# Attention stage with paired maxima and exponentials, regrouped score banks and moved value products

## The diff under test

One `tensor_reduce` takes the maxima of two heads and one activation the exponentials of two heads. The six banks are shared out anew: two pairs for scores, a single pair for transposed scores. The eight value products of a batch are put into other slots: none in slots 2 and 6, two in slots 3 and 7. The cast of a weight piece is split into three parts in slots 4, 5 and 7. The means of `ctx` move from slots ahead of the first batch to steps 0 to 7, ahead of the value rows in slot 4, in a part of `shared`, with a copy by VectorE; the two products behind them move to steps 9 and 11.

```diff
-        scores = ps("scores", [P, 3, 2 * D])
-        scores_t = ps("scores_t", [P, 3, 2 * D])
+        scores = ps("scores", [P, 2, 2, 2 * D])
+        scores_t = ps("scores_t", [P, 2, 2 * D])
...
-        def values_of(k, j):
-            return (k, 1 + j // 2, j % 2) if j < 6 else (k + 1, 0, j - 6)
+        def values_in(k, j):
+            if j < 2:
+                return [(k, 1, j)]
+            if j == 3:
+                return [(k, 2, st) for st in range(ST)]
+            if j in (4, 5):
+                return [(k, 3, j - 4)]
+            return [(k + 1, 0, st) for st in range(ST)] if j == 7 else []
+        def piece_parts(src, dst):
+            n = src.shape[1]
+            ends = [n * i // PIECE_PARTS for i in range(PIECE_PARTS + 1)]
+            return [(src[:, a:b], dst[:, a:b]) for a, b in zip(ends, ends[1:])]
...
             def score_waits(n, j):
-                if 16 * n + 2 * j >= 2:
-                    pe.wait_ge(s["max_done"], 16 * n + 2 * j - 1)
+                if 8 * n + j >= 2:
+                    pe.wait_ge(s["max_done"], 8 * n + j - 1)
...
             def turned_waits(n, j):
-                if 16 * n + 2 * j >= 2:
-                    pe.wait_ge(s["exp"], 16 * n + 2 * j - 1)
+                if 8 * n + j >= 1:
+                    pe.wait_ge(s["exp"], 8 * n + j)
...
+            def mean_products(k):
+                if 0 <= k < MEAN_STEPS:
...
+                    for e in range(2):
+                        b = 2 * k + e
+                        for c in range(C):
+                            pe.matmul(two_means[:, c, e:e + 1], context[:, b, c * P:(c + 1) * P], weight[:], start=True, stop=True)
...
             def step(k):
                 for j in range(8):
                     pairs(k, j)
-                    n, g, st = values_of(k, j)
-                    if on(n):
-                        values(n, g, st)
+                    if j == 4 and on(k + 1):
+                        value_rows(k + 1)
+                    for n, g, st in values_in(k, j):
+                        if on(n):
+                            values(n, g, st)
...
-            def exponent(n, u):
+            def exponents_of(n, i):
+                g, r = i // 2, (2 * i + 2) % 4
+                act.wait_ge(s["prob_mm"], 8 * n + i + 1)
...
+                act.activation(probs[:, (4 * n + g) % 3, r:r + 2], scores_t[:].rearrange("p e (s t) -> p e s t", s=ST),
                                ACT.Exp, scale=HD ** -0.5).then_inc(s["exp"], 1)
...
-                    if j == 4 and on(k + 6):
+                    if j == 1 and on(k + 6):
                         normalise(k + 6)
-                    if j == 5 and 1 <= k <= PIECES:
-                        i = k - 1
-                        for c, (src, dst, scale) in enumerate(weight_piece(dram, w, stage, i)[1]):
-                            act.wait_ge(s["piece_scaled"], cuts_before(i) + c + 1)
-                            act.activation(dst[0], src, ACT.Copy).then_inc(s["piece_high"], 1)
+                    if j in PART_SLOTS and 1 <= k <= PIECES:
+                        weights_high(k - 1, PART_SLOTS.index(j))
...
-            def maximum(n, u):
+            def pair_maxima(n, j):
+                g, r = divmod(2 * j, 4)
+                dve.wait_ge(s["score_mm"], 8 * n + j + 1)
...
+                dst = neg_max[:, n % 2].rearrange("p (r g s) -> p r g s", r=4, g=GROUPS)[:, r:r + 2, g]
+                dve.tensor_reduce(dst, scores[:, j % 2].rearrange("p e (s t) -> p e s t", s=ST),
                                   AX.X, ALU.max, negate=True).then_inc(s["max_done"], 1)
```

More of the change, by code:

```diff
@@ L37 @@
 PIECES = 10
+PIECE_PARTS = 3
+PART_SLOTS = (4, 5, 7)
+MEAN_STEPS = NB // 2
+MIDDLE_STEP, SUMMARY_STEP = 9, 11
 HIGH_LOW = ((0, 0), (0, 1), (1, 0))
@@ L161, in front_phase @@
                   "stats", "moments", "base", "rstd", "shift", "xn",
-                  "proj_turned", "proj_cols", "table_turned", "table_high", "table_low", "mean_mm", "mean_t", "summary", "summary_out",
+                  "proj_turned", "proj_cols", "table_turned", "table_high", "table_low", "mean_t", "summary", "summary_out",
                   "qk_mm", "part_high", "part_low", "parts_out", "stack_in", "score_mm", "max_done", "max_turned", "max_cut", "max_out", "max_in",
@@ L174, in front_phase @@
         flat = shared[:].rearrange("p a t -> p (a t)")
-        means = sums[:].rearrange("p g t -> p (g t)")
+        all_sums = sums[:].rearrange("p g t -> p (g t)")
+        two_means = shared[:, 1, 0:2 * C].rearrange("p (c e) -> p c e", c=C)
         turned_c = scores_t[:, 1, 0:C * EXPERTS].rearrange("p (c e) -> p c e", c=C)
-        table_cuts = [(scores_t[:, 2], [w["table_down"][:, a, 0] for a in range(2)]),
-                      (scores_t[:, 0], [w["table_down"][:, a, 1] for a in range(2)]),
-                      (turned_c, [w["centroids"][:, a] for a in range(2)])]
+        table_cuts = [(all_sums, [w["table_down"][:, a, 0] for a in range(2)]),
+                      (turned_c, [w["centroids"][:, a] for a in range(2)]),
+                      (scores_t[:, 0], [w["table_down"][:, a, 1] for a in range(2)])]
         cells = flat.rearrange("p (n x) -> p n x", x=16)
@@ L194, in turned_pair @@
             return (k, j + 4) if j < 4 else (k + 1, j - 4)
-        def values_of(k, j):
-            return (k, 1 + j // 2, j % 2) if j < 6 else (k + 1, 0, j - 6)
-        def mean_batches(k, j):
-            at = 8 * (k + 2) + j - 3
-            return range(2 * at, 2 * at + 2) if k < 0 and 0 <= at < NB // 2 else range(0)
+        def values_in(k, j):
[10 more added lines that the diff above has]
+            return [(src[:, a:b], dst[:, a:b]) for a, b in zip(ends, ends[1:])]
         def moves_until(i):
@@ L263, in step @@
                     else:
-                        sp.wait_ge(s["prob_mm"], 16 * (n - RING) + 16)
+                        sp.wait_ge(s["prob_mm"], 8 * (n - RING) + 8)
                     if n == 0:
@@ L282, in step @@
                     sp.dma_start(rows[0:EXPERTS, TABLE_K], dram["L0_ffn_centroids"]).then_inc(s["rows_in"], 16)
-                if k == LAST:
+                if k == SUMMARY_STEP + 2:
                     sp.wait_ge(s["summary"], 1)
@@ L323, in score @@
                 rows_of = slice(32 * r, 32 * r + MASK_ROW + 1)
-                mm = pe.matmul(scores[:, (16 * n + u) % 3, tt * D:(tt + 1) * D], stack[rows_of, n % RING, 0, g, tt * P:(tt + 1) * P],
+                mm = pe.matmul(scores[:, u // 2 % 2, u % 2, tt * D:(tt + 1) * D], stack[rows_of, n % RING, 0, g, tt * P:(tt + 1) * P],
                                stack[rows_of, n % RING, 1, g, :], start=True, stop=True)
-                if tt == ST - 1:
+                if u % 2 == 1 and tt == ST - 1:
                     mm.then_inc(s["score_mm"], 1)
@@ L339, in score_t @@
                 rows_of = slice(32 * r, 32 * r + MAX_ROW + 2)
-                mm = pe.matmul(scores_t[:, (16 * n + u) % 3, st * D:(st + 1) * D], stack[rows_of, n % RING, 1, g, st * P:(st + 1) * P],
+                mm = pe.matmul(scores_t[:, u % 2, st * D:(st + 1) * D], stack[rows_of, n % RING, 1, g, st * P:(st + 1) * P],
                                stack[rows_of, n % RING, 0, g, :], start=True, stop=True)
-                if st == ST - 1:
+                if u % 2 == 1 and st == ST - 1:
                     mm.then_inc(s["prob_mm"], 1)
@@ L362, in values @@
                 if st == 0:
-                    pe.wait_ge(s["exp"], 16 * n + 4 * g + 4)
+                    pe.wait_ge(s["exp"], 8 * n + 2 * g + 2)
                     if g == 0:
                         pe.wait_ge(s["v_done"], n + 1)
-                    if n == 0:
-                        pe.wait_ge(s["mean_t"], 1)
-                    elif g == 0:
+                    if g == 0 and n > 0:
                         pe.wait_ge(s["sums_evac"], n)
@@ L378, in maxima @@
             def maxima(n):
-                pe.wait_ge(s["max_done"], 16 * n + 16)
+                pe.wait_ge(s["max_done"], 8 * n + 8)
                 if n >= 2:
@@ L393, in value_rows @@
                     pe.wait_ge(s["x1"], n - 1)
+                mean_products(n - 1)
                 for st in range(ST):
@@ L396, in value_rows @@
                 mm.then_inc(s["v_mm"], 1)
+            def mean_products(k):
+                if 0 <= k < MEAN_STEPS:
+                    if k == 0:
+                        pe.wait_ge(s["weight"], 2)
+                    for e in range(2):
+                        b = 2 * k + e
+                        pe.wait_ge(s[f"ctx_in{b // CHUNK_B}"], 16)
+                        for c in range(C):
+                            pe.matmul(two_means[:, c, e:e + 1], context[:, b, c * P:(c + 1) * P], weight[:], start=True, stop=True)
+                if k == MIDDLE_STEP:
+                    pe.wait_ge(s["mean_t"], MEAN_STEPS)
+                    pe.wait_ge(s["proj_bias_in"], 32)
+                    pe.wait_ge(s["factors"], 2)
+                    for e in range(C):
```

(84 more changed lines are left out.)

## The computation

```python
q, k, v = Wq @ target + bq, Wk @ source + bk, Wv @ source + bv   # per batch, 16 heads of 8
dot = einsum('bhdt,bhds->bhts', q, k) / sqrt(8)                   # 256 x 256 per head
dot = mask * dot - (1 - mask) * 1e6
amap = softmax(dot, axis=-1) * mask
out = einsum('bhts,bhds->bhdt', amap, v)
x = x + out                 # then routed FFN, a decayed-sum block over ctx, a second FFN
```

## Baseline

| | before |
|---|---|
| median of 3 runs | 836.29 us (826.75 to 840.90) |
| profiled execution, its own time | 828.86 us |
| its span in the trace | 827.0 us |
| TensorE matmul busy | 701.7 us, 85% |
| VectorE busy | 553.0 us, 67% |
| ScalarE busy | 448.8 us, 54% |

### Its profile

How to read it: one execution, slowest core, us unless ns; L and a number is a source line. 1 busy time by engine, 2 the same in 40 slices (tenths; PEclk the granted TensorE clock), 3 DMA queues, 4 the chain that set the end, 5 groups by cost and what they waited for, 6 DMA issues and landing times.

```text
span 827.0 us, 14807 instructions
## 1 busy us (share of the span) xinstructions
PE 701.7 (85%) x5653; PEld 408.2 (49%) x5653; DVE 553.0 (67%) x1182; ACT 448.8 (54%) x788; POOL 305.4 (37%) x232
## 2 busy tenths in 40 slices
PE   3778665676777795999999999999999897899996
PEld 1543222222223232666676666666665564566654
DVE  4768686677888843655379558946966865564645
ACT  2146677677776565774575666466553433334231
POOL 3000643446331002564458437743743412122120
PEclk9858898787989897999999999999999999999999
DMA  4722232423232003000100100010000000000000
GB/s 136 227 62 78 76 94 79 130 57 95 78 84 61 18 4 132 29 1 1 46 2 1 46 1 1 2 46 1 2 1 1 0 27 1 1 26 1 26 1 26
DMA packets 38925, 35.11 MB, mean 42 GB/s; under 512 B 6180, under 2 KB 34376, under 8 KB 38728
## 3 DMA queue, kind: packets, MB, share of 16 engines
q1 hardware_dynamic: 38856, 34.17, 13.7%
HBM read 25.49 MB, written 8.68 MB: 41 GB/s over the span
## 4 chain that ended last, share of the span: by engine, by line
PE 43%; DVE 11%; ACT 3%; issue 3%; POOL 0%; DVEq 0%; ACTq 0%; POOLq 0%
PE ps_h L1119 12%; PE ps_o L1138 11%; PE ps_h L1180 6%; PE ps_o L1194 2%; PE ps_turn L1180 2%; PE ps_o L1221 2%; PE ps_turn L1206 2%; DVE act_h L1550 2%; PE ps_side L1153 1%; DVE w L1676 1%; ACT w L1387 1%; DVE mix_stats L1562 1%; PE ps_turn L1213 1%; DVE y L1588 1%; DVE x L1592 1%
## 5 line engine op out<-in xcount | busy, mean ns | idle before, releaser
L653 DVE TENSOR_REDUCE neg_max<-scores 128x2 f32<-128x512 f32 x256 | 164.2, 680 | 60.5 <-PE scores L324 59.3
L539 ACT ACTIVATE probs<-scores_t 128x512 f32<-128x512 f32 x256 | 140.3, 597 | 79.8 <-PE scores_t L340 76.7
L1808 POOL TENSOR_TENSOR hidden<-act_h,hidden 128x512 f16<-128x512 f32 (+1 forms) x100 | 120.0, 1201 | 127.5 <-ACT hidden L1354 127.3
L1138 PE MATMUL ps_o<-w,hidden 128*128 128x256 f16 x1056 | 131.6, 273 | 0.0
L1119 PE MATMUL ps_h<-x_t,w 128*128 128x512 f16 x528 | 128.3, 379 | 0.0
L372 PE MATMUL sums<-probs,v_wide 128*32 128x256 f32 x1024 | 95.6, 451 | 34.9 <-ACT out_sums L546 32.5
L1550 DVE TENSOR_TENSOR act_h<-act_h,gates 128x512 f32<-128x512 f32 x88 | 71.9, 817 | 74.6 <-ACT act_h L1343 71.3
L1138 PEld LDWEIGHTS ps_o<-w,hidden 128*128 128x128 f16 x1056 | 103.3, 98 | 24.8
L1343 ACT ACTIVATE act_h<-ps_h,b 128x512 f32<-128x512 f32 x88 | 60.8, 691 | 86.4 <-PE ps_h L1119 85.6
L1814 POOL TENSOR_TENSOR hidden<-act_h,hidden 128x512 f16<-128x512 f32 x32 | 38.5, 1202 | 143.5 <-ACT hidden L1375 143.5
L324 PE MATMUL scores<-stack 25*128 25x256 f16 x512 | 58.9, 312 | 37.6 <-DVE neg_max L653 15.9
(11 more groups left out here) (209 smaller groups left out, 1086.6 us busy)
## 6 DMA issues: line engine op xcount, KB each, us to landing
parts_room<-part SPq DMA_DIRECT2D x48, 128.0 KB, 2.0
stack<-parts_room SPq DMA_DIRECT2D x64, 96.0 KB
stage<-in_L_ffn_routed_w_dram SPq DMA_DIRECT2D x8, 704.0 KB, 4.6
x<-in_x_dram SPq DMA_DIRECT2D x4, 512.0 KB, 7.1
context<-in_ctx_dram SPq DMA_DIRECT2D x4, 512.0 KB, 6.8
summary<-summary_room SPq DMA_DIRECT2D x1, 2048.0 KB, 7.5
out_dram<-x SPq DMA_DIRECT2D x8, 256.0 KB, 2.2
stage<-in_L_ffn_gate_w_dram SPq DMA_DIRECT2D x4, 256.0 KB, 3.2
```

The costliest lines, as they stand in the source:

```text
L539: act.activation(probs[:, (4 * n + g) % 3, r], scores_t[:, (16 * n + u) % 3, :].rearrange("p (s t) -> p s t", s=ST), ACT.Exp, scale=HD ** ...
L653: dve.tensor_reduce(neg_max[:, n % 2, at:at + ST], scores[:, (16 * n + u) % 3, :].rearrange("p (s t) -> p s t", s=ST), AX.X, ALU.max, nega ...
L1138: mm = pe.matmul(ps_o[:, q // 2, q % 2, :], hidden[0:rows, n % BUFS, a, q * P:(q + 1) * P], rhs, start=(i == 0 and k == 0 and q % 2 == 0), ...
L1808: pool.tensor_tensor(hidden[0:rows, n % BUFS, 1], act_h[0:rows, n % BUFS], hidden[0:rows, n % BUFS, 0], ALU.subtract).then_inc(s["h_low"], 1)
```

## Expected

The prediction took the front phase to be set by waits between TensorE, VectorE and ScalarE, with no engine full. Its sum was 836 - 21 - 10 + 7 + 3 = 815 us, range 790 to 838 us.

## Timing with the edit

Run time went up by 4.7%.

| | before | after |
|---|---|---|
| median | 833.87 us (10 runs) | 869.46 us (10 runs, 862.78 to 872.77) |
| ratio, 95% interval | | 1.0471 (1.0423 to 1.0519) |
| profiled execution, its own time | 828.86 us | 867.77 us |
| its span | 827.0 us | 866.0 us |
| ScalarE busy, VectorE busy | 448.8, 553.0 us | 442.1, 548.5 us |

What follows compares the result with a forecast made beforehand.

Steps and rivals of the forecast that it cites:

- two thirds of this stall: Slot 6, front phase: moving the value products and splitting the cast gains two thirds of a 31.8 us stall, 21 us.
- two maxima at 1.36 us: VectorE, front phase: merging saves 0.1 us a pair, 13 us in 16 steps, of which 10 us was counted.
- a tenth of 69 us: Transposed scores, every slot: waiting for both exponentials exposes up to 0.54 us; value products fill most, so 7 us lost.
- the means inside the steps: Front phase: the means of `ctx`, now inside the steps, cost 3 us.
- the strongest way to the other side: Front phase: TensorE and ScalarE lock, 69 us lost against 31 gained, 874 us; slower by over 2% had chance 0.13.

## Looking back

### Why the prediction was wrong

The main cause of the measured loss is one line that the prediction did not price at all: the normalisation of `x`, moved from slot 4 to slot 1 in ScalarE's program. Put back alone it brings the changed kernel from 869.46 to 834.68 us, about level with the kernel before (ratio 1.007, 1.000 to 1.014); moved alone in the kernel before, it makes that 3.1% slower (855.52 against 835.16 us). In slot 1 it waits for products that TensorE issues in slot 2, 2.3 us in each of ten steps, and the exponentials behind it, which were ready to run, wait with it. ScalarE is busy for only 51% of the span and the instruction takes 0.60 us; its place in the program costs far more than its length.

Most of this loss is not idle time of TensorE but longer matmuls, for which the prediction's sum had no term. With 5653 matmuls in both, TensorE is busy for 730.4 us of a span of 866.0 us in the changed kernel, and for 700.4 us of 827.9 us with the normalisation put back: 30.0 of the 38.1 us between the two profiled executions are busy time. Between 60 and 260 us the granted clock of TensorE, as a share of full speed, is 0.73 in the first and 0.87 in the second.

Point by point:

- The prediction said that in slot 6 the first value products wait for the emptied sums, and that two thirds of this stall, 21 us, are gained. The mechanism was right, and the wait (31.8 us) is gone from the changed trace. The size was off: with the regrouped slots and the split cast alone the kernel took 824.17 us against 835.16, ratio 0.9907, 8 to 11 us. The split cast starts one slot earlier and there waits for GpSimd (2.83 us in one step), so much of the stall moved to slot 5, which grew from 1.26 to 2.66 us.
- It took two maxima at 1.36 us, 0.1 us of it saved by merging, worth 10 us. The 1.36 us were twice the mean of one instruction; two that follow each other overlap. The kernel before has such a pair in 1.27 us, and the merged instruction takes 1.22 us, so 0.05 us are saved. The exponentials go from 1.08 us for two in a row to 1.02 us for one. No run did the merging alone, and what it gives at the end stays open.
- It took the single pair of banks for transposed scores to expose a tenth of 69 us (0.54 us in each slot), 7 us. This is the other step that failed. With two banks as the only edit the kernel before took 861.33 us against 836.15, ratio 1.0332: 25 to 28 us, about four times the term. The value products run during the exponentials (0.64 us of 1.08 us), but the turn itself, 0.62 us from the end of one pair of exponentials to the start of the next, is no longer hidden: a quiet slot, with scores, exponentials and value products alone, takes 1.64 us in the changed kernel and 1.71 us in that run, against 1.23 us. So nearly the whole 0.54 us was exposed there, and not a tenth. Other waits became shorter in that run (the value products' wait for the emptied sums fell from 32.5 to 20.0 us), and TensorE's idle time grew by 1.5 us only; the other 29.1 of the 30.6 us by which the span grew are longer matmuls.
- It took the means inside the steps to cost 3 us. No run isolates them. In the changed kernel with the normalisation put back, slot 4 takes 3.2 us on the mean of the eight steps with mean products and 2.0 us in steps 8 and 10, which have none, about 10 us in eight steps; against that, step 0 begins at 56.8 us where it began at 61.7 us.
- As the strongest way to the other side it named that the single pair locks TensorE and ScalarE in step, 874 us. The time came near (869 us) by luck, for another reason: without the misplaced normalisation the same single pair ends at 835 us, where the regrouping and the rest of the change have paid for it.

What the runs leave open is the split of that last balance: the single pair (27 us) and the regrouping (8 to 11 us) were each measured in the kernel before, not in the changed one, and the rest of the change was measured only together.

On the exponentials: 597 ns for 512 and 1022 ns for 1024 elements is 0.83 ns an element, and two in a row take 1.08 us, some 0.11 us under twice one. The Trainium skill, ScalarE: Activation LUTs, section "What ACT_TABLE_LOAD costs", gives a fixed cost and 0.833 ns an element, and says that instructions back to back overlap by about 93 ns. The trace agrees on the time an element, and comes near on the overlap.

### What to carry to other kernels

Before moving an instruction in an engine's program, write down what it waits for and in which slot that is issued: an instruction that waits for a later slot of another engine holds up everything behind it, however short it is and however idle its engine. Taking a ring from three banks to two makes the hand-over visible in each turn (a quiet slot grew from 1.23 to 1.71 us here, with 0.62 us of hand-over), and its price is to be read from there, not from a share of the length of the work. When TensorE is made to wait, compare its busy time for the same matmuls too: here 30 of 38 us of a loss stood there and not in its waits. Merging saves only what two instructions in a row take beyond the merged one (1.27 against 1.22 us), not twice the mean of one.

### What the runs showed of the hardware

The late instruction cost more than the waits that it made, since the same matmuls took longer at a lower granted clock. (The granted clock is that of TensorE, as a share of full speed.) The stretch from 60 to 260 us, with the busy time of TensorE's matmuls and weight loads, VectorE, ScalarE and GpSimd (and number of instructions), then the granted clock, the DMA share and GB/s; first the kernel before:

```profile
60.00:260.00 200.00, 142.00 (x1646) 53.32 (x1642) 152.46 (x317) 138.38 (x244) 84.05 (x29) 0.84 0.29 82
```

Then the changed kernel:

```profile
60.00:260.00 200.00, 150.18 (x1467) 66.54 (x1464) 126.18 (x193) 116.18 (x145) 76.92 (x21) 0.73 0.26 76
```

Then the changed kernel with the normalisation put back:

```profile
60.00:260.00 200.00, 150.60 (x1763) 66.23 (x1763) 151.68 (x232) 136.93 (x171) 83.11 (x28) 0.87 0.30 86
```

The granted clock is 0.73 of full speed in the changed kernel and 0.87 with one instruction in another place. The changed kernel is busy for the same 150 us as that one and gets 1467 matmuls done where the other has 1763. In the timeline of the changed kernel a pair of score products that took 0.28 us takes 0.40 us after TensorE had stood for 1.75 us; of the two levels, 2.4 and 1.2 GHz, a granted 0.73 means that it spent about half of this stretch at the lower one.

Steps 0 to 9 hold the same work in the last two kernels (1508 and 1509 recorded matmuls). First the changed kernel, then the one with the normalisation put back:

```profile
58.47:262.35 203.88, 153.47 (x1508) 67.59 (x1505) 129.24 (x196) 118.75 (x147) 77.81 (x22) 0.73 0.26 76
56.78:229.52 172.74, 131.70 (x1509) 57.66 (x1506) 129.15 (x197) 119.19 (x147) 78.16 (x23) 0.85 0.31 89
```

Of the 31.1 us between them, 21.8 us are busy time of TensorE and 9.4 us its idle time. In two kernels that were made slower from the kernel before it is the same: over the whole span, with 5653 matmuls in each, 29.1 of 30.6 us are busy time with two banks alone (clock 0.76 between 60 and 260 us), and 22.2 of 26.7 us with the normalisation moved alone (0.79). No run holds the clock, so it is not known how much of this would have come back as waits at full speed.

What brings the clock down is not settled. In the changed kernel each of the 11 falls of the clock in steps 0 to 9 comes during or just behind a wait of TensorE of over 1 us, of which there are 14 in these steps. But the kernel with the regrouped slots alone has 21 waits of 1 us or more in these steps and keeps 0.86. The Trainium skill, TensorE: Matmul & The Clock Gate, section "A second HAM failure mode: psum-queue depth-cycling", describes another kernel: cycling through PSUM banks, TensorE idles briefly and often between groups of matmuls, and the clock swings between its two levels. The trace agrees in part: the clock is 0.73 in the changed kernel and 0.76 with two banks alone, both with a single pair; but with the normalisation put back TensorE also waits for its pair in quiet slots and keeps 0.87, and with the normalisation moved alone the clock is 0.79 with three banks.
